# Two GNN layers on one core: edge filters scattered once into slot order, then read by plain loads

**Profile.** The page is one execution under the profiler, slowest core; times in us unless marked ns, Lnnn a source line. Parts: engine busy times, 40 slices in busy tenths (PEclk is TensorE's granted clock), DMA queues, the critical chain, the costliest instruction groups (busy, mean ns, idle before and its releaser), DMA issues.

```text
span 941.3 us, 9793 instructions
## 1 busy us (share of the span) xinstructions
PE 766.7 (81%) x2928; PEld 438.7 (47%) x2934; DVE 499.2 (53%) x1355; ACT 310.9 (33%) x705; POOL 563.9 (60%) x561
## 2 busy tenths in 40 slices
PE   0089778799999989997789899999767767677996
PEld 0066433345454538554444577544333333333785
DVE  7651633466665532875555300022277778888655
ACT  0123733366666640000003211100055555556112
POOL 6887773777774001777778777573077777776000
PEclk9999997699999996999989899999878898999999
DMA  8410983355578441555540130674156666664001
GB/s 258 87 5 4 320 242 90 81 135 147 143 209 298 144 145 59 139 156 154 147 134 4 37 92 3 198 216 122 33 161 188 183 187 187 190 187 149 1 2 54
DMA packets 62003, 124.50 MB, mean 132 GB/s; under 512 B 21283, under 2 KB 25684, under 8 KB 60702
## 3 DMA queue, kind: packets, MB, share of 16 engines
q0 software_dynamic: 28560, 69.11, 27.9%
q1 hardware_dynamic: 26520, 54.18, 17.8%
q10 hardware_dynamic: 6872, 0.59, 0.6%
HBM read 85.40 MB, written 38.25 MB: 131 GB/s over the span
## 4 chain that ended last, share of the span: by engine, by line
PE 55%; POOL 20%; issue 7%; DMA 6%; DVE 5%; ACT 3%; ACTq 3%; SPq 0%; POOLq 0%; DVEq 0%
POOL ARENA L610 9%; PE PS L1284 8%; PE PS L1472 8%; PE PS L1495 7%; PE PS L1436 4%; PE PS L1538 4%; PE PS L1321 4%; PE PS L1282 3%; POOL ARENA L580 2%; DMA s_table<-ARENA 2%; POOL BIG L597 2%; PE PS L1345 2%; PE PS L1370 2%; PE PS L1367 2%; PE PS L1447 2%
## 5 line engine op out<-in xcount | busy, mean ns | idle before, releaser
L513 POOL DMA_INDIRECT slots_dram<-BIG,pos x160 | 195.1, 1219 | 61.1 <-issue 56.9
L1525 PE MATMUL PS<-ARENA,O 128*128 128x512 f32 x168 | 102.2, 693 | 56.8 <-ACT ARENA L800 56.6
L610 POOL DMA_INDIRECT ARENA<-x_table,slots x84 | 93.8, 1116 | 63.6 <-DMA x_table<-ARENA 38.2
L1436 PE MATMUL PS<-ARENA,O 128*128 128x512 f32 x176 | 102.6, 674 | 16.4 <-DVE ARENA L1104 16.4
L580 POOL DMA_INDIRECT ARENA<-v_table,gidx x48 | 49.9, 1039 | 90.9 <-DVE ARENA L1104 78.7
L568 POOL DMA_INDIRECT logit<-s_table,gidx x88 | 83.7, 951 | 33.9 <-issue 26.5
L1284 PE MATMUL PS<-wf,WO 128*125 128x512 f32 x160 | 95.5, 680 | 0.1
L1056 DVE TENSOR_REDUCE cmax_all<-PS 128x8 f32<-128x1024 f32 x44 | 53.9, 1226 | 71.2 <-PE PS L1370 69.9
L800 ACT ACTIVATE ARENA<-ARENA,slots 128x128 f32<-128x128 f32 x252 | 81.5, 386 | 0.1
L680 ACT ACTIVATE WP<-PS,rcut 125x512 f32<-125x512 f32 x80 | 55.0, 688 | 66.4 <-PE PS L1284 60.3
L1472 PE MATMUL PS<-BIG 128*128 128x320 f32 x256 | 72.1, 446 | 1.6 <-ACT BIG L766 1.6
(11 more groups left out here) (290 smaller groups left out, 1363.7 us busy)
## 6 DMA issues: line engine op xcount, KB each, us to landing
w_table<-WP SPq DMA_DIRECT2D x80, 224.0 KB
BIG<-in_L_gnn_W_dram SPq DMA_DIRECT2D x17, 256.0 KB, 2.6
s_table<-ARENA SPq DMA_DIRECT2D x3, 1280.0 KB, 8.3
s_table<-ARENA SPq DMA_DIRECT2D x3, 1220.0 KB, 9.8
slots_dram<-BIG,pos POOLq DMA_INDIRECT x160, 2.7
BIG<-in_L_gnn_W_dram SPq DMA_DIRECT2D x5, 512.0 KB, 3.7
w_table<-WP SPq DMA_DIRECT2D x80, 26.0 KB
BIG<-in_L_gnn_Wqkv_dram SPq DMA_DIRECT2D x4, 512.0 KB, 9.5
```

The source lines that it names most:

```text
L513: pool.indirect_dma_start(out=slots_dram[k][:, :], out_offset=bass.IndirectOffsetOnAxis(ap=pos[:, k, c:c + 1], axis=0), in_=pack[k][:, c, ...
L610: pool.indirect_dma_start(out=xg[:, c % XR, :, :].rearrange("p j f -> p (j f)"), out_offset=None, in_=x_table[:, :], in_offset=bass.Indire ...
L1436: pe.matmul(PS[:, ds(tile, 1), :].rearrange("p a n -> p (a n)"), O[:, m, :], msgs[:, m, :], start=False, stop=False)
L1525: pe.matmul(scatter_bank(tile), O[:, c % 4, :], M[:, c % 3, 0:4, :].rearrange("p m f -> p (m f)"), start=False, stop=False)
```

**Old kernel.**

- time, median of 3 (lowest to highest): 950.73 us (943.87 to 954.13)
- profiled execution: its time, its span: 943.04 us, 941.3 us
- busy PE, DVE, ACT, POOL: 766.7, 499.2, 310.9, 563.9 us
- busy share PE, DVE, ACT, POOL: 81%, 53%, 33%, 60%
- mean granted TensorE clock: 0.936
- DMA: 124.50 MB, mean 132 GB/s
- chain that ended last, by engine: PE 55%, POOL 20%, issue 7%, DMA 6%, DVE 5%

**Task.**

```python
# layer 0: attention over edges, 8 heads
a = einsum('ehd,ehd->eh', q[src], k[dst]) + dist_attn + path_attn
e = exp(a - segment_max(a, dst)[dst])
agg = segment_sum(v[src] * (e / segment_sum(e, dst)[dst])[:, :, None], dst)
h1 = node_feature + agg @ Wo + bo
x = h1 + gelu(layer_norm(h1) @ W1 + b1) @ W2 + b2
# layer 1: filtered messages (idx_i = src, idx_j = dst)
xs = x[:, :C] @ W_in2f_s ; xv = x[:, C:] @ W_in2f_v      # tables of atoms
sj, vj = xs[idx_j], xv[idx_j]                            # gathers
W = (softplus_shifted(f_ij @ Wf1 + bf1) @ Wf2 + bf2) * rcut_ij[:, None]
m_s = stack(sj, dot(vj, u)) * W[:, :2*C]                 # u: unit vector of the edge
m_v = stack(sj * u, vj) * W[:, 2*C:4*C]
agg = segment_sum(concat(m_s, m_v), idx_i)
```

**Patch.**

- The filters' bias `bf2` is no longer added by a product on TensorE. After the filters are stored, each column is loaded again into one of seven staging buffers, VectorE adds bias times cutoff weight, and GpSimd scatters the rows (6 words of edge record, 512 words of filter) to their slots in `slots_dram[1]`. Eight of the 80 columns are scattered among the value gathers, the others behind them; VectorE's share is spread over the value, output projection, W1 and W2 stages. Six more scatters write the empty slots.
- The separate scatters and the reload of layer 1's edge records are gone; the records are stored beside the filters.
- In the last loop the 84 filter chunks come by plain loads from SyncE's queue, 32 buffers deep; GpSimd only gathers atom rows and copies the key column. The loads start behind the last scatter and the last product of W1.
- The product that spreads the maxima takes three bf16 parts in place of one f32 operand; VectorE splits and subtracts three times.
- Small parameter vectors are loaded as contiguous rows and transposed on TensorE. W2 is loaded before the value stage ends, in place of during W1's products. The store of `x_table` is issued by ScalarE.

```diff
-    SCATTER_EVERY = 4
-    QB = 15
+    QB = 10
     MXB = -(-PAIRS // QB)
     QUADS0 = CH0 // 4
...
+        slots_dram = [dram("slots0_dram", [CH0 * P, W0]), dram("slots1_dram", [E + PADS * P, SW])]
...
+        w_table = dram("w_table", [EC, EP, SW])
...
+        cm3 = carve(PAIRS * 6 * H, BF16).rearrange("p (c q z h) -> p c q z h", q=3, z=2, h=H)
...
-        cm2 = sb("cm2", [P, PAIRS, 2, H])
...
-                        sp.dma_start(w_table[c, a:b, :], w_st[c % WS][a:b, :]).then_inc(S(f"st_w{c % WS}"), 16)
-
-            store_filters(range(FIRST_JOBS))
+                        sp.dma_start(w_table[c, a:b, W1:SW], w_st[c % WS][a:b, :]).then_inc(S(f"st_w{c % WS}"), 16)
...
+            sp.wait_ge(S("exp_done"), MXB)
+            for c in range(EC):
+                if c == SR - 1:
+                    sp.wait_ge(S("padded"), 16 * PADS)
+                if c >= SR:
+                    sp.wait_ge(S(f"scattered1_{c % SR}"), 16 * (c // SR))
+                for a, b in pieces(EP):
+                    sp.dma_start(stage[c % SR][a:b, :], w_table[c, a:b, :]).then_inc(S(f"staged{c % SR}"), 16)
+
...
+            for b in range(SR):
+                sp.wait_ge(S(f"scattered1_{b}"), scattered_from(b))
+            sp.wait_ge(S("wo_mm"), NT)
+            sp.wait_ge(S("tr_ps"), len(WO_STEPS))
+            sp.wait_ge(S("h0_read"), NT)
+            sp.wait_ge(S("w1_mm"), FT)
+            for c in range(CH):
+                if c >= WR:
+                    sp.wait_ge(S("read_done"), c - WR + 1)
+                    sp.wait_ge(S("agg1_mm"), c - WR + 1)
+                    sp.wait_ge(S("keyed"), c - WR + 1)
+                sp.dma_start(w_buf(c), slots_dram[1][c * P:(c + 1) * P, :]).then_inc(S(f"w_in{c % WR // 8}"), 16)
             for t in range(NT):
...
+            def scatter_rows(c):
+
+                pool.wait_ge(S("biased"), c + 1)
+                pool.indirect_dma_start(
+                    out=slots_dram[1][:, :], out_offset=bass.IndirectOffsetOnAxis(ap=pos[:, 1, c:c + 1], axis=0),
+                    in_=stage[c % SR][0:EP, :], in_offset=None).then_inc(S(f"scattered1_{c % SR}"), 16)
...
+                if c == VR:
+                    for b in range(WS):
+                        pool.wait_ge(S(f"st_w{b}"), w_stored(b))
+                    pool.wait_ge(S("job_ps"), len(JOBS))
+                    link(pool.memset(pad_rows, 0.0))
+                    link(pool.memset(pad_rows[:, 0:1], -1.0))
+                    pool.wait_ge(S("pads"), 1)
+                    for n in range(PADS):
+                        pool.indirect_dma_start(
+                            out=slots_dram[1][:, :], out_offset=bass.IndirectOffsetOnAxis(ap=pad_pos[:, n:n + 1], axis=0),
+                            in_=pad_rows, in_offset=None).then_inc(S("padded"), 16)
...
-                if c >= VR and (c - VR) % SCATTER_EVERY == 0:
-                    scatter_column(1, (c - VR) // SCATTER_EVERY)
-            for c in range(-(-(CH0 - VR) // SCATTER_EVERY), EC):
-                scatter_column(1, c)
-            reload(1)
-            pool.wait_ge(S("ld_slots1"), 16)
-            for b in range(WS):
-                pool.wait_ge(S(f"st_w{b}"), w_stored(b))
-            pool.wait_ge(S("wo_mm"), NT)
-            pool.wait_ge(S("tr_ps"), len(WO_STEPS))
-            pool.wait_ge(S("h0_read"), NT)
-
-            def filters_in(c):
-
-                pool.indirect_dma_start(
-                    out=w_buf(c), out_offset=None, in_=w_table[:, :, :].rearrange("c p f -> (c p) f"),
-                    in_offset=bass.IndirectOffsetOnAxis(ap=slots1[:, c, 2:3].bitcast(I32), axis=0)
-                ).then_inc(S(f"w_in{c % WR // 8}"), 16)
-
-            for c in range(WR):
-                if c == W_LATE:
-                    pool.wait_ge(S("w1_mm"), FT)
-                filters_in(c)
+                if c >= VR and (c - VR) % 8 == 7:
+                    scatter_rows((c - VR) // 8)
+            for c in range((CH0 - VR) // 8, EC):
+                scatter_rows(c)
+
             pool.wait_ge(S("st_x"), 16 * TILE_PIECES)
             for c in range(CH):
+                pool.wait_ge(*w_landed(c))
+                pool.tensor_copy(out=keys[:, c:c + 1], in_=w_buf(c)[:, 0:1]).then_inc(S("keyed"), 1)
                 if c >= XR:
                     pool.wait_ge(S("read_done"), c - XR + 1)
                 pool.indirect_dma_start(
                     out=xg[:, c % XR, :, :].rearrange("p j f -> p (j f)"), out_offset=None, in_=x_table[:, :],
-                    in_offset=bass.IndirectOffsetOnAxis(ap=slots1[:, c, 1:2].bitcast(I32), axis=0)
+                    in_offset=bass.IndirectOffsetOnAxis(ap=w_buf(c)[:, 1:2].bitcast(I32), axis=0)
                 ).then_inc(S(f"x_in{c % XR // 2}"), 16)
-                for n in range(refilled(c), refilled(c + 1)):
-                    filters_in(WR + n)
...
-            act.dma_start(bf_col[:, :], A["L1_gnn_bf2"][0:FW].rearrange("(b p) -> p b", p=P), allow_slow_non_contiguous=True
-                          ).then_inc(S("ld_bf2"), 16)
-            for i, name in enumerate(("L0_gnn_ln1_g", "L0_gnn_ln1_b", "L0_gnn_ln2_g", "L0_gnn_ln2_b")):
-                act.dma_start(lnp[:, i, :], A[name].rearrange("(k p) -> p k", p=P), allow_slow_non_contiguous=True).then_inc(S("ld_small"), 16)
-            act.dma_start(b1col[:, :], A["L0_gnn_b1"].rearrange("(k p) -> p k", p=P), allow_slow_non_contiguous=True).then_inc(S("ld_small"), 16)
-            act.dma_start(qk_bias[:, :], A["L0_gnn_bqkv"][0:2 * D].rearrange("(k p) -> p k", p=P), allow_slow_non_contiguous=True).then_inc(S("ld_small"), 16)
+                act.dma_start(wf1[j * NRBF:(j + 1) * NRBF, j, :], A["L1_gnn_Wf1"]).then_inc(S("ld_net"), 16)
...
+            for name, count in (("L0_gnn_ln1_g", KT), ("L0_gnn_ln1_b", KT), ("L0_gnn_ln2_g", KT), ("L0_gnn_ln2_b", KT),
+                                ("L0_gnn_b1", FT), ("L0_gnn_bqkv", 2 * KT), ("L1_gnn_bf1", 1)):
+                act.dma_start(small_rows[at:at + count, :], A[name][0:count * P].rearrange("(k p) -> k p", p=P)).then_inc(S("ld_small"), 16)
+                at += count
...
+            link(dve.tensor_copy(out=cm_parts[:, 0], in_=cmax))
+            link(dve.tensor_tensor(out=cm_rest, in0=cmax, in1=cm_parts[:, 0], op=ALU.subtract))
+            link(dve.tensor_copy(out=cm_parts[:, 1], in_=cm_rest))
+            link(dve.tensor_tensor(out=cm_parts[:, 2], in0=cm_rest, in1=cm_parts[:, 1], op=ALU.subtract))
...
-                mx = PS[:, mx_bank(b), 0:width * 2 * H].rearrange("p (c h) -> p c h", h=H)
-                dve.tensor_tensor(out=mx_rows(b), in0=mx_rows(b), in1=mx, op=ALU.subtract).then_inc(S("shifted"), 1)
+                mx = PS[:, mx_bank(b), 0:width * 6 * H].rearrange("p (c q k) -> p q c k", q=3, k=2 * H)
+                for part in range(2):
+                    link(dve.tensor_tensor(out=mx_rows(b), in0=mx_rows(b), in1=mx[:, part], op=ALU.subtract))
+                dve.tensor_tensor(out=mx_rows(b), in0=mx_rows(b), in1=mx[:, 2], op=ALU.subtract).then_inc(S("shifted"), 1)
...
+            def add_bias(columns):
+
+                for c in columns:
+                    dve.wait_ge(S(f"staged{c % SR}"), 16 * EDGE_PIECES * (c // SR + 1))
+                    rows_c = stage[c % SR][0:EP, W1:SW]
+                    dve.scalar_tensor_tensor(out=rows_c, in0=brow[0:EP, 2 * D:], scalar=rcut[:, c:c + 1], in1=rows_c,
+                                             op0=ALU.mult, op1=ALU.add).then_inc(S("biased"), 1)
...
+                if c % 8 == 4 and c < 80:
+                    add_bias(range(c // 8, c // 8 + 1))
...
+                add_bias(range(10 + 3 * t, 13 + 3 * t))
...
+            add_bias(range(25, EC - 24))
...
+            add_bias(range(EC - 24, EC - 16))
...
+                if t < 4:
+                    add_bias(range(EC - 16 + 4 * t, EC - 12 + 4 * t))
...
+            def one_hot(c, key):
+
+                dve.tensor_scalar(O[:, c % 4, :], iota_n[:, :], local[:, 1, c:c + 1], key, ALU.add, ALU.is_equal).then_inc(S("oh3_done"), 1)
...
-                    pe.matmul(bank[0:EP, :], ones_b[:, 0:EP], bf2[:, :], start=True, stop=False)
                     pe.wait_ge(S("h_sb"), g + 1)
-                    ins = pe.matmul(bank[0:EP, :], hid[g % 2][:, j * EP:(j + 1) * EP], wf2[:, :], start=False, stop=True)
+                    ins = pe.matmul(bank[0:EP, :], hid[g % 2][:, j * EP:(j + 1) * EP], wf2[:, :], start=True, stop=True)
...
-                at = slice(p % QB * 2 * H, (p % QB + 1) * 2 * H)
+                at = slice(p % QB * 6 * H, (p % QB + 1) * 6 * H)
                 ins = pe.matmul(PS[:, mx_bank(p // QB), at], OTf[:, p * P:(p + 1) * P],
-                                cm2[:, p, :, :].rearrange("p z h -> p (z h)"), start=True, stop=True)
+                                cm3[:, p].rearrange("p q z h -> p (q z h)"), start=True, stop=True)
                 ins.then_inc(S("mx_mm"), 1)
```

(77 more changed lines are left out.)

223 lines of the change are left out of this document (102 added, 121 removed).

**Outcome.** Change in run time: -3.5%.

| | before | after |
|---|---|---|
| time, median of 4 (lowest to highest) | 950.95 us (943.87 to 954.13) | 916.62 us (914.64 to 920.49) |
| ratio, 95% interval | | 0.9654 (0.9591 to 0.9716) |
| span of the profiled execution | 941.3 us | 915.2 us |
| granted TensorE clock | 0.936 | 0.933 |

The kernel is 34.3 us faster by medians.

What follows compares the result with a forecast made beforehand. It took TensorE to bound the filter and maxima stage, GpSimd the value stage and last loop. Savings of 22 + 8 + 12 + 4 - 5 + 14 = 55 us off 950.7 gave 896 us, between 868 and 932.

Steps and rivals of the forecast that it cites:

- the loop: Last loop: GpSimd loses the filter gathers, so 2.08 us a chunk in place of 2.25 over 84 chunks: 14 us off.
- the staging: Added bias operations in the output projection and a late start of the filter loads: 5 us more.
- the values: Value stage: nine fewer scatters on GpSimd give 14 us, of which 12 are counted.
- The rival: Last loop takes 239 us at 184 GB/s, staging ring 25 us late: about 980 us; slower by over 1%: 0.06.
- The filters: Filter stage: TensorE loses 80 bias products, 34 us; evictions and stores pace part of the rest, so 22 us off.
- Maxima and start: Product of the maxima in bf16 saves net 8 us; small vectors arriving sooner at the start save 4.

Runs made afterwards that it cites:

- second trace: Kernel before, with only the loop's 44 filter chunks fetched by plain loads from SyncE's queue instead of GpSimd's gathers; 913.55 us, ratio 0.9582.

**Why the prediction was right in direction and range, and 21 us too hopeful.**

The forecast was 896 us, between 868 and 932; the kernel takes 916.62 us where it took 950.95, a ratio of 0.9654 (0.9591 to 0.9716).

**The main cause of the gain** is that GpSimd no longer issues the filter rows of the last loop. That loop fell from 187.6 to 154.3 us. The part alone, with the kernel before otherwise unchanged and its 44 filter chunks in the loop fetched by plain loads from SyncE's queue (in edge order, so not the right rows), brought the kernel from 949.32 to 913.55 us and the loop from 187.6 to 151.6. As large a gain ahead of it, 29.1 us of span up to the output projection (most of it from the bias products), was given back by the new path of the filter rows through staging buffers: 35.8 us more between the start of the output projection and the loop.

**In the range partly by luck.** Of the terms of the forecast, the loop brought 19 us more than its 14, while the staging cost 31 us more than its 5 and the values brought 16 less than their 12. The first error hid a good part of the other two.

**The loop: right mechanism, the size too small.** I took GpSimd as the limit of the old loop and put the new pace at 2.08 us a chunk, a gain of 14 us. It was 154.3/84 = 1.84, a gain of 33.3. The step that failed was the allowance on VectorE's floor: 115.5 us busy of 146, at 2.25 us a chunk, is 1.8 us, and I added 0.28 us of waits that are not there once its operands are present. VectorE is busy 20.00 of 20 us in the new loop. What VectorE was busy for each chunk in the loop that starved it was nearly the new pace.

The Trainium skill, page "DMA: Bandwidth & Descriptors", section "Issuing engines are not separate DMA queues", says that starting DMAs on several engines saves only the sequencer's time, "which is usually small relative to the DMA itself". Here that time was the limit: 1.1 us of GpSimd and a gap of 0.3 for each gather, at a DMA share of 0.62, and taking the issues away won 36 us.

**The rival: its loop did not come, its late ring did.** I had priced the volume of the loop at 239 us, if the DMA engines stayed at 184 GB/s. They reached 295 in the loop, at a share of 0.91, and VectorE stayed fed; 184 was what GpSimd had asked for, not what the engines could give. Nor does all of the volume fall into the loop: the first 32 of the 84 filter chunks were asked for from 672.5 us on, and the loop began at 696.2. The other half of the rival, a staging ring that runs 25 us late, came true and was still too small.

**The filters: right, for a slightly wrong reason.** I counted 22 of the 34 us of bias products; the stretch fell by 19.3, or by 24.2 against a second trace of the old stage (201.4 us). With 80 equal products put back, the changed kernel took 945.46 us and the stretch 29.2 us longer, so TensorE did set this stage's pace. But the 34 us were too many: the product behind a bias product starts 0.35 us after it, not 0.425, which makes 28. The granted clock with the products put back was 0.89 in this stretch, against 0.94 without them, so a part of the 29.2 can be the clock. Storing the edge records by two early DMAs in place of 160 small ones gave 920.96 us; it cut ScalarE's waits for stores behind 200 us from 20.6 to 6.9 us, and cost as much at the start, where the burst held back attention's edge records by 12 us. Whether the small stores hold the stage stays open.

**Maxima and start: right in sum.** Together 13.5 us against 12 forecast, though the start brought 7.9 for 4 and the maxima 5.6 for 8 (9.1 against the second trace). The product itself fell from 16.5 us to under 2; the split into three parts, and a copy of 5.2 us on ScalarE ahead of the product, took some of it.

**Values: wrong.** I expected 12 us from nine scatters fewer on GpSimd; the stretch grew by 3.7. GpSimd's gathers did get the room: from the first to the last of the 66 in this stretch it took 115 us in both kernels, and 11.6 of the 115 after the change were one wait. The first bias column stands in VectorE's program behind the fifth message, and its staging load, issued behind the 4 MB of W2, landed after 13.05 us; VectorE waited 12.4 us for it, and GpSimd and TensorE behind it. But taking the wait away does not bring the 12 us either. With VectorE's bias and its waits left out, the stretch is 7.4 us shorter (123.0 against 130.4), only 3.7 under the 126.7 of before: TensorE is busy 107 of these 123 us. The step that failed is taking GpSimd as the only limit; once it is relieved, TensorE is next.

**The staging ring: the step that failed most.** "Added bias operations in the output projection and a late start of the filter loads cost 5." It was 35.8: 12.1 in the projection and its normalisation, 15.7 in W2, 8.3 behind W2 (W1 itself ran 0.3 quicker). I priced VectorE's 0.75 us for a column and missed what it waits for. A column's turn is a load, the bias and a scatter, about 18 us; the forecast has no term for it. Scatters of 2 KB rows land after 8.1 us, where the 24 to 44 byte scatters of before took 2.7. Seven buffers pass a column each 2.7 us, and VectorE, which runs in order, passes every late column on to the normalisation and to W2's sums, and so to TensorE. Two runs show it. With the bias operations and their waits taken off VectorE, and every load and scatter kept (the filters then lack their bias), the kernel took 877.67 us and this stretch 196.5 us, near the 190.6 of before; that run does not tell the waits from the operations. With only the 15 columns of the output projection moved behind it, the operations being as many as ever, the time rose to 933.97 us: W1 began 8 us sooner, the ring started 26.4 us later at the same pace, and W2 ended 28.5 us later. So the ring's timetable weighs more than the work of the bias. With five buffers in place of seven it was 939.39 us. The ring's pace follows from the buffers and from the load of the DMA engines together: each column took 1.16 times as long with 5/7 of the buffers, and the scatters landed in 7.3 us in place of 8.1.

An estimate by the Trainium skill, page "DMA: Bandwidth & Descriptors", section "Anatomy of one DMA — SWDGE (gpsimd) path", 2.0 us plus the bytes over 436 GB/s, gives 2.6 us for a scatter of 259 KB. The trace has 8.1 us at the median, 5.7 at least, so it disagrees for scatters into DRAM beside other traffic; the gathers of atom rows (256 KB), at 3.7 us before the change, lie nearer to it.

**A smaller term at the end of that stretch.** From W2's last product to the loop the kernel takes 26.9 us in place of 18.6, and 25.0 with the bias off VectorE, so most of these 8 us have nothing to do with the bias. The filter loads are asked for from 672.5 us on, just ahead of the atom rows' last store, and take the DMA engines: that store took 7.57 us in place of 2.22, and the first gather of atoms 6.16 in place of 3.40.

**What to carry to other kernels.**

When an added step is cheap in engine time, price the wait that comes with it: the round trip of its buffer divided by the number of buffers (18 us by seven here, 2.7 us measured) is the pace at which an in-order engine can take it, and every instruction behind it inherits a missed turn. Here the bias on VectorE cost 39 us, more than the 29 us that its product had cost on TensorE. To give such a step to an engine that nothing critical runs on is the obvious next try, and no run here made it. In a loop that is fed by GpSimd's gathers, count issues before bytes: moving half of the filter stream to plain loads on another queue was worth as much (913.55 us) as the whole of this change (916.62). Those loads took the rows in the wrong order, though; rows in slot order are what the staging ring is for, so its cost belongs to that gain unless the order comes cheaper.

**What the runs showed of the hardware that was not expected.**

- Plain loads of 259 KB and atom gathers together ran at 295 GB/s in the loop (share 0.91), and at 392 GB/s in the 17 us while the ring of 32 buffers filled, where gathers alone had shown 184 at a share of 0.62.
- Scatters of 2 KB rows to DRAM landed 5.7 to 11.1 us after issue (median 8.1) at a DMA share of about 0.75; scatters of 24 to 44 byte rows 2.5 to 8.5 us (median 2.7). The issue itself cost GpSimd the same, 1.19 us at the median.
- Two stores of together 10,000 rows of 24 bytes (0.24 MB) filled the DMA engines: 57 GB/s at a share of 1.34 over 20 us, and a scatter issued meanwhile landed after 14.66 us in place of 2.67.
- A bf16 product of 3 rows by 512 columns is listed with 0.425 us, but the next product started 0.35 us behind it; the filter column's f32 product of two passes took 0.96 us counted the same way (233.09 to 234.05 us).
